# Second cross attention: the row maxima of four heads transposed together, and masked per head on the way back

### What does this kernel compute?

```python
def _L1_xattn_ref(q, k, v, q_norm_w, k_norm_w, w_out):   # 16 heads, 4 key heads, T = 512, head size 32
    ...
    q = q * cos + _rotate_half(q) * sin
    k = k * cos + _rotate_half(k) * sin
    qg = q.reshape(B, N_KV_HEADS, g, T, hd)
    scores = jnp.einsum('bgnqd,bgkd->bgnqk', qg, k) * scale
    causal = jnp.tril(jnp.ones((T, T), bool))
    scores = jnp.where(causal, scores, jnp.asarray(-1e+30, scores.dtype))
    attn = jax.nn.softmax(scores, axis=-1)
    out = jnp.einsum('bgnqk,bgkd->bgnqd', attn, v)
    ...
    return out @ w_out.T
...
x = x + jnp.tanh(g_xattn[0]) * _L0_xattn_ref(_layernorm(x, axis=-1), ctx_512, ...)
x = x + jnp.tanh(g_ffn[0]) * _L0_ffn_ref(_layernorm(x, axis=-1), ...)
x = x + jnp.tanh(g_xattn[1]) * _L1_xattn_ref(_layernorm(x, axis=-1), ctx_512, ctx_512, ...)
x = x + jnp.tanh(g_ffn[1]) * _L1_ffn_ref(_layernorm(x, axis=-1), ...)
```

### What does the change do?

One transpose for each query tile takes the parts of all four heads (8 columns) into 8 rows of one PSUM bank; four transposes and one bank fill make a group's rows, where sixteen transposes and two fills did. Each head's copy of qaT now has 8 rows behind the 96. ScalarE writes them with four copies of 8 x 512, one for each head, each with a scale per partition (tile own) that is 1 in that head's two rows and 0 in the others. kT's constant rows are 8 as well, and the second matmul contracts over 104 rows in place of 98. The first three copies count on a semaphore of their own (rows_read), the fourth on e_read, and TensorE waits for the copy of the head that it comes to. One semaphore is merged into another (winv_ready into w_scale_ready), and VectorE forms own once at the start.

```diff
--- before.py
+++ after.py
@@ -1470,7 +1470,7 @@
     inputs = g["inputs"]
     kaug, qaug, xk_ready, q_ready = prep.kaug, prep.qaug, prep.xk_ready, prep.q_ready
     khi2_ready, klo_ready, qlo_ready = prep.khi2_ready, prep.klo_ready, prep.qlo_ready
-    AUG, FULL = 3 * HD, 3 * HD + 2
+    AUG, FULL = 3 * HD, 3 * HD + 2 * GROUP
     ONE_PAIR = (1.0 + 15.0 / 8192.0) / 128.0
     QUERY_UNITS = [(0, 0, 4), (1, 0, 2), (1, 2, 2)] + [(i, n, 1) for i in (2, 3) for n in range(GROUP)]
     KEY_UNITS = [(k, n, 1) for k in (0, 1) for n in range(GROUP)] + [(2, 0, 2), (2, 2, 2), (3, 0, 4)]
@@ -1478,7 +1478,7 @@
     GROUPS = BATCH * KV_HEADS
     UNITS = GROUPS * PER
     SPAN = KV_HEADS * PER
-    ROWS_AT = (PER + 1, PER + 2)
+    ROWS_AT = PER + 1
     LAG = PER + 4
     WIDTH = [SEQ - k * P for k in range(TILES)]
     START = [GROUP * sum(WIDTH[:k]) for k in range(TILES)]
@@ -1508,6 +1508,7 @@
     psum = t("psum", [P, GROUP, WIDTH[1]])
     stage = t("stage", [P, STAGES, ROOM])
     wabs, wtot, winv = t("wabs", [P, NP]), t("wtot", [P, 2]), t("winv", [P, 2])
+    own = t("own", [P, GROUP])
 
     s_ps = [ps(f"c_s{k}", [P, SEQ], where=ph) for k in range(2)]
     e_ps = [ps(f"c_e{k}", [P, SEQ], where=ph) for k in range(3)]
@@ -1529,13 +1530,13 @@
     early_done, early_read = s("early_done"), s("early_read")
     tr_done, tr_read = s("tr_done"), s("tr_read")
     s_done, max_ready, nparts_ready = s("s_done"), s("max_ready"), s("nparts_ready")
+    rows_read = s("rows_read")
     e_done, e_read, psum_ready = s("e_done"), s("e_read"), s("psum_ready")
     av_done, av_read, den_done, rden_ready, expanded, attn_ready = (
         s("av_done"), s("av_read"), s("den_done"), s("rden_ready"), s("expanded"), s("attn_ready"))
     y_done, y_read = s("y_done"), s("y_read")
     w_loaded = [s(f"w_loaded{k}") for k in range(STAGES)]
-    wabs_ready, wtot_ready, wtot_done, w_scale_ready, winv_ready = (
-        s("wabs_ready"), s("wtot_ready"), s("wtot_done"), s("w_scale_ready"), s("winv_ready"))
+    wabs_ready, wtot_ready, wtot_done, w_scale_ready = s("wabs_ready"), s("wtot_ready"), s("wtot_done"), s("w_scale_ready")
     scaled_ready, clipped, w_ready = s("w_scaled"), s("w_clipped"), s("w_ready")
 
     def region(slot, k):
@@ -1568,9 +1569,8 @@
     for u in range(END):
         if 0 <= u - LAG < UNITS:
             EXP_FILL[u - LAG] = len(EXP_FILL) + len(ROWS_FILL)
-        for k in range(2):
-            if u >= ROWS_AT[k] and (u - ROWS_AT[k]) % PER == 0 and (u - ROWS_AT[k]) // PER < GROUPS:
-                ROWS_FILL[(u - ROWS_AT[k]) // PER, k] = len(EXP_FILL) + len(ROWS_FILL)
+        if u >= ROWS_AT and (u - ROWS_AT) % PER == 0 and (u - ROWS_AT) // PER < GROUPS:
+            ROWS_FILL[(u - ROWS_AT) // PER] = len(EXP_FILL) + len(ROWS_FILL)
 
     def exp_of(G, r):
 
@@ -1744,7 +1744,7 @@
             def row_parts(G):
                 dve.wait_ge(max_ready, (G + 1) * PER)
                 if G >= 2:
-                    dve.wait_ge(e_done, ROWS_FILL[G - 2, 1] + 1)
+                    dve.wait_ge(e_done, ROWS_FILL[G - 2] + 1)
                 last = small.mark(nc.vector.tensor_copy(nparts[:, G % 2, :, :, 0], nmax[:, G % 2, :, :]))
                 dve.wait_ge(step, last)
                 nc.vector.tensor_tensor(nparts[:, G % 2, :, :, 1], nmax[:, G % 2, :, :], nparts[:, G % 2, :, :, 0],
@@ -1786,13 +1786,15 @@
                 nc.vector.tensor_scalar(w1_scale[:, 1:2], den_ps[:, 1:2], 1.0 / (INTER * DIM), 1e-5,
                                         ALU.mult, ALU.max).then_inc(w_scale_ready, 1)
                 dve.wait_ge(w_scale_ready, 2)
-                nc.vector.reciprocal(winv[:], w1_scale[:]).then_inc(winv_ready, 1)
+                nc.vector.reciprocal(winv[:], w1_scale[:]).then_inc(w_scale_ready, 1)
 
             nc.vector.tensor_copy(mask[:], maskf[:]).then_inc(setup, 1)
             for k in range(EARLY):
                 if EARLY_BY[k] == "dve":
                     early_out(k)
             choices()
+            nc.vector.tensor_reduce(own[:], ident[:, AUG:FULL].rearrange("p (n c) -> p n c", n=GROUP), axis=AX, op=ALU.add
+                                    ).then_inc(setup, 1)
             for u in range(END):
                 if u < UNITS:
                     maximum(u)
@@ -1837,12 +1839,14 @@
                 act.wait_ge(tr_done, later(k))
                 nc.scalar.activation(turned_to(what, b), heads_of(tr_ps[:]), ACT.Copy).then_inc(tr_read, 1)
 
-            def rows_out(G, k):
-                fill = ROWS_FILL[G, k]
+            def rows_out(G):
+                fill = ROWS_FILL[G]
                 act.wait_ge(e_done, fill + 1)
-                h = G % KV_HEADS * GROUP + 2 * k
-                nc.scalar.activation(qaT[AUG:FULL, h:h + 2, :], row_ps[fill % 3][AUG:FULL, :].rearrange("p (h n) -> p h n", h=2),
-                                     ACT.Copy).then_inc(e_read, 1)
+                if G == 0:
+                    act.wait_ge(setup, 6)
+                for n in range(GROUP):
+                    nc.scalar.activation(qaT[AUG:FULL, G % KV_HEADS * GROUP + n, :], row_ps[fill % 3][AUG:FULL, 0:SEQ],
+                                         ACT.Copy, scale=own[AUG:FULL, n:n + 1]).then_inc(rows_read if n < GROUP - 1 else e_read, 1)
 
             def exponentials(u):
                 G, r = group(u)
@@ -1868,7 +1872,7 @@
 
             def scale_piece(q):
                 act.wait_ge(w_loaded[(NP + q) % STAGES], 16 * ((NP + q) // STAGES + 1))
-                act.wait_ge(winv_ready, 1)
+                act.wait_ge(w_scale_ready, 3)
                 which = 0 if q < GATES else 1
                 chunk = stage_of(NP + q)
                 nc.scalar.activation(chunk, chunk, ACT.Copy, scale=winv[:, which:which + 1], bias=MAGIC).then_inc(scaled_ready, 1)
@@ -1883,10 +1887,9 @@
             for u in range(END):
                 if 0 <= u - LAG < UNITS:
                     exponentials(u - LAG)
-                for k in range(2):
-                    G, r = group(u - ROWS_AT[k])
-                    if r == 0 and 0 <= G < GROUPS:
-                        rows_out(G, k)
+                G, r = group(u - ROWS_AT)
+                if r == 0 and 0 <= G < GROUPS:
+                    rows_out(G)
                 G, r = group(u - WEIGHED - TILES)
                 if r == 0 and 0 <= G < GROUPS:
                     weighed_out(G)
@@ -1958,16 +1961,14 @@
                                             start=False, stop=True)
                 last.then_inc(s_done, 1)
 
-            def rows(G, k):
-                fill = ROWS_FILL[G, k]
-                if k == 0:
-                    pe.wait_ge(nparts_ready, G + 1)
+            def rows(G):
+                fill = ROWS_FILL[G]
+                pe.wait_ge(nparts_ready, G + 1)
                 if fill >= 3:
                     pe.wait_ge(e_read, fill - 2)
-                for m in range(2):
-                    for i in range(TILES):
-                        at = m * SEQ + i * P
-                        last = nc.tensor.transpose(row_ps[fill % 3][AUG:FULL, at:at + P], nparts[:, G % 2, i, 2 * k + m, :], ident_h[:])
+                for i in range(TILES):
+                    last = nc.tensor.transpose(row_ps[fill % 3][AUG:FULL, i * P:(i + 1) * P],
+                                               nparts[:, G % 2, i, :, :].rearrange("p n c -> p (n c)"), ident_h[:])
                 last.then_inc(e_done, 1)
 
             def shifted(u):
@@ -1975,8 +1976,10 @@
                 b, grp = G // KV_HEADS, G % KV_HEADS
                 k, n, heads = KEY_UNITS[r]
                 fill = EXP_FILL[u]
-                if r == 0:
-                    pe.wait_ge(e_read, ROWS_FILL[G, 1] + 1)
+                if r < GROUP - 1:
+                    pe.wait_ge(rows_read, (GROUP - 1) * G + r + 1)
+                elif r == GROUP - 1:
+                    pe.wait_ge(e_read, ROWS_FILL[G] + 1)
                 if fill >= 3:
                     pe.wait_ge(e_read, fill - 2)
                 width = WIDTH[k]
@@ -2048,10 +2051,9 @@
                     pe.wait_ge(wo_loaded, 16)
                 if 0 <= u - LAG < UNITS:
                     shifted(u - LAG)
-                for k in range(2):
-                    G, r = group(u - ROWS_AT[k])
-                    if r == 0 and 0 <= G < GROUPS:
-                        rows(G, k)
+                G, r = group(u - ROWS_AT)
+                if r == 0 and 0 <= G < GROUPS:
+                    rows(G)
                 for k in range(EARLY, len(TURNS)):
                     if TURN_AT[k] == u:
                         turn(k)
```

### What does the profiler show before the change?

One profiled execution on the slowest core, in us unless ns is written; L12 is line 12 of the kernel. 1 busy time (PEld: TensorE's weight loads), 2 busy tenths in 40 slices (PEclk: granted clock), 3 DMA queues, 4 the chain that ended last, 5 costly groups with the idle time before them and its releaser, 6 DMA issues. The chain is left out here.

```text
span 805.9 us, 13636 instructions
## 1 busy us (share of the span) xinstructions
PE 655.1 (81%) x5140; PEld 360.5 (45%) x5174; DVE 641.9 (80%) x978; ACT 613.2 (76%) x813; POOL 381.4 (47%) x494
## 2 busy tenths in 40 slices
PE   8863276767748876679999998799999979999996
PEld 6431133334314432346555555456555544555553
DVE  3689999999999899887687578846655438999994
ACT  3787689999878998478886588649964626988885
POOL 0116516565587658366266136522211325666652
PEclk9977579899979998879999999899999989999999
DMA  8910220000000000532322012112210010001011
GB/s 302 406 18 0 82 75 2 0 1 1 1 0 1 0 1 1 182 97 72 102 88 87 1 37 73 50 37 77 80 41 1 2 37 1 27 27 40 27 40 52
DMA packets 21905, 43.72 MB, mean 54 GB/s; under 512 B 3920, under 2 KB 8528, under 8 KB 21072
## 3 DMA queue, kind: packets, MB, share of 16 engines
q1 hardware_dynamic: 21840, 42.85, 15.8%
HBM read 38.61 MB, written 4.19 MB: 53 GB/s over the span
## 5 line engine op out<-in xcount | busy, mean ns | idle before, releaser
L1740 DVE TENSOR_REDUCE c_nmax<-c_s 128x1 f32<-128x384 f32 (+3 forms) x176 | 108.5, 633 | 77.8 <-PE c_s L1957 77.6
L1857 ACT ACTIVATE c_probs<-c_e 128x512 f32<-128x512 f32 (+1 forms) x176 | 94.7, 559 | 51.1 <-PE c_e L1987 49.9
L1665 POOL TENSOR_TENSOR c_psum<-c_probs 128x1536 f32<-128x1536 f32 x16 | 56.7, 3541 | 134.0 <-ACT c_probs L1857 134.0
L1418 PE MATMUL b_y<-w2q,b_q2T 128*128 128x512 bf16 x254 | 70.7, 429 | 42.8 <-DVE b_q2T L1122 19.9
L1954 PE MATMUL c_s<-c_kT,c_qaT 96*128 96x128 f16 (+3 forms) x256 | 72.0, 314 | 22.5 <-DVE c_nmax L1740 21.3
L2306 PE MATMUL d_gu<-gateq,d_xqT 128*128 128x512 bf16 (+1 forms) x369 | 80.6, 360 | 2.8 <-issue 2.3
L1389 PE MATMUL b_up<-shared,b_xqT 128*128 128x512 bf16 x242 | 69.4, 407 | 3.5 <-ACT hidden L1284 2.4
L1985 PE MATMUL c_e<-c_qaT,c_kT 98*128 98x512 f16 (+3 forms) x256 | 68.9, 303 | 3.4 <-ACT c_qaT L1844 2.9
L1418 PEld LDWEIGHTS b_y<-w2q,b_q2T 128*128 128x128 bf16 x256 | 25.4, 106 | 79.1 <-issue 28.8
L1954 PEld LDWEIGHTS c_s<-c_kT,c_qaT 96*128 96x128 f16 x256 | 25.2, 100 | 67.9 <-DVE c_nmax L1740 45.8
L439 POOL TENSOR_TENSOR c_xsin<-c_xw,ssin 128x256 f32<-128x256 f32 x32 | 31.9, 1014 | 44.6 <-DVE c_xw L420 44.6
(11 more groups left out here) (245 smaller groups left out, 1839.6 us busy)
## 6 DMA issues: line engine op xcount, KB each, us to landing
c_stage<-in_gateT SPq DMA_DIRECT2D x16, 704.0 KB, 4.1
c_stage<-in_downT SPq DMA_DIRECT2D x6, 768.0 KB, 4.5
xs<-in_x SPq DMA_DIRECT2D x4, 1024.0 KB, 15.1
a_w1f<-in_w1T SPq DMA_DIRECT2D x2, 2048.0 KB, 17.1
hidden<-in_w2T SPq DMA_DIRECT2D x2, 2048.0 KB, 21.7
out<-xs SPq DMA_DIRECT2D x16, 256.0 KB, 2.0
b_ln_g<-in_ln_g SPq DMA_DIRECT2D x1, 1024.0 KB, 4.9
b_ln_b<-in_ln_b SPq DMA_DIRECT2D x1, 1024.0 KB, 7.1
```

Source lines behind the costliest of these rows:

```text
L1418: last = nc.tensor.matmul(y_ps[:], q2T[:, n % 2, c, :], w2q[:, c, :], start=(c == 0), stop=(c == IC - 1))
L1665: nc.gpsimd.tensor_tensor(psum[:], region(slot, 0)[:, :, P:], region(slot, 1), ALU.add).then_inc(psum_ready, 1)
L1740: nc.vector.tensor_reduce(nmax[:, G % 2, i, n:n + heads], s_ps[u % 2][:, 0:heads * (i + 1) * P].rearrange("p (n k) -> p n k", n=heads), ax ...
L1857: nc.scalar.activation(probs[:, G % 2, at:at + width], e_ps[fill % 3][:, 0:width], ACT.Exp).then_inc(e_read, 1)
```

### How long did it take before?

| what | value |
|---|---|
| time, median of 3 (lowest to highest) | 809.83 us (809.54 to 810.36) |
| profiled execution, first to last instruction | 805.9 us |
| profiled execution's own time | the page gives none beside the span |
| mean granted TensorE clock | 0.930 |
| busy, share of the span: TensorE, VectorE, ScalarE, GpSimd | 81%, 80%, 76%, 47% |
| copies of the maxima into qaT (ScalarE, line 1844) | 32, mean 1017 ns |
| exponentials (ScalarE, line 1857) | 176, mean 559 ns |

### What did the forecast say?

TensorE was taken to bound the second cross attention; about 92% of its 10.8 to 14.5 us saving, near 10 us, less 3 for ScalarE's longer block and VectorE, was given as -7.3 us: 802.5 us, between 797 and 810.

### What happened to the run time?

Faster: a run takes 0.76% less time than it did.

The changed kernel takes 803.98 us (803.45 to 806.55, 5 runs), the kernel before 809.83 us (809.27 to 812.46, 5 runs) beside it. The ratio is 0.9924, with a 95% interval of 0.9901 to 0.9947: faster by 0.76%, about 6 us.

A forecast was written before the change was run, and what follows sets the result against it.

The forecast's parts named there:

- the sum behind it: Second cross attention: near 10 us of TensorE's saving reaches the end, 3 us taken off, given as -7.3 us.
- TensorE is the bound, and 92% of the time taken off it reaches the end, about 10 us.: Second cross attention: TensorE sets the pace, busy 267.57 of 290.00 us; about 92% of its saving, near 10 us, counts.
- The size of the piece: TensorE's transposes: 12 of 16 per group go, 0.67 to 0.9 us per group, 10.8 to 14.5 us over 16 groups.
- had put these copies aside: ScalarE's copies of the maxima: ScalarE has room, and TensorE waited for them only 2.9 us in all.
- Four copies of 512 cost 2.0 to 2.4 us against 2.03, up to 0.4 us per group, and 3 us at the end with the rest.: ScalarE's row copies: up to 0.4 us more per group; 3 us off for the longer block and where VectorE leads.
- Ninety-six, 98 and 104 rows take the same.: Second matmul's contraction: eight rows instead of two do not lengthen it, since 96 and 98 already take the same.
- The block of four stalls TensorE, to 819 us.: Four copies ahead of ScalarE's exponentials free banks 1.4 us later per group; TensorE stalls, 819 us; chance of slower 0.15.

### Why was the prediction right in its time and wrong in its reason?

The forecast was 802.5 us, and 803.98 us was measured; but the sum behind it does not hold. The main cause of the gain is the place of the second half of the maxima in the loop, not the number of transposes: with nothing changed but that the second set of transposes and its copy follow the first at once, instead of one unit later, the kernel before took 802.37 us, a ratio of 0.9893 (0.9873 to 0.9913), which is 8.7 us of gain where the whole change has 6.2. The change has this move in it, since one transpose set for all four heads stands where the first set stood.

- **TensorE is the bound, and 92% of the time taken off it reaches the end, about 10 us.** This step failed. It rested on TensorE's busy share (267.57 of 290 us). Taking twelve of a group's sixteen transposes out of the kernel before gained 2.2 us (ratio 0.9973, 0.9962 to 0.9984) with the two sets a unit apart, and nothing that shows with the two sets together (803.10 us, ratio 0.9897, 0.9877 to 0.9918, against 0.9893 with sixteen). The size of the piece was right: the transposes' busy time between 350 and 640 us fell from 19.4 to 6.0 us with the change. What was wrong is that a busy engine was taken for one that sets the end. With the sets together, 192 transposes fewer in 16 groups are 10.6 us (an estimate from 1.05 us for sixteen in a row and 0.22 for one alone), but TensorE's busy time in the stage (the second cross attention) fell by 5.6 us only, and its idle time rose by 5.7. The rest of the 10.6 us came back in longer matmuls (321 against 314 ns in the mean for the scores matmuls) at a lower granted clock, 0.915 to 0.921 over four executions against 0.923 to 0.927 with sixteen transposes. The idle time rose mostly where the scores matmuls wait for VectorE's maxima, from 21.0 to 24.4 us. So what TensorE was spared went about half into waiting and half into slower matmuls; how much either costs at the end was not tried by itself. The Trainium skill, on the page "Perfetto Trace Analysis", section "Identifying the Most-Contended Engine", says that the matmul busy share is not a good measure of how close a kernel is to TensorE's roofline. No run here tests the roofline itself; what the runs show is that at 92% busy less work on TensorE brought no gain that shows.
- **What the forecast did not see: the second set moves one unit forward.** The diff says so in the line that sets where the rows stand (ROWS_AT). The forecast had put these copies aside, since TensorE's matmuls waited for them only 2.9 us in all; moved, they were worth three times that. In the kernel before, the second copy stood on ScalarE behind an exponential and in some groups behind a piece of the weights: in one group its transposes ended at 379.98 us and its copy started at 381.68. The first matmul of the next group needs that copy. Moved together, TensorE's wait on the copies (3.3 us on weight loads and 2.9 us on matmuls before) is gone from the list of waits. The stage is 7.6 us shorter with the move, 3.6 us of it in TensorE's idle time and 4.0 in its busy time, though the matmuls are the same; so the wait on the copies is not the whole of the gain, and by which way the rest comes is not shown. Moving the rows of the changed kernel one unit later, in turn, took back 3.2 us (808.11 us, ratio 0.9964, 0.9951 to 0.9977), though there the recorded wait on the copies did not grow, so the way in which that run loses is open too.
- **Four copies of 512 cost 2.0 to 2.4 us against 2.03, up to 0.4 us per group, and 3 us at the end with the rest.** The block measured 2.40 us, and its price at the end was 3.9 us: with two copies of 1024 in place of the four, the changed kernel took 801.17 us (ratio 0.9876, 0.9858 to 0.9895, against 0.9924). One copy takes 668 ns where 0.51 to 0.60 was read, but copies overlap, so the block was sized well. (10 us less 3 is 7.0, not the 7.3 of the sum.)
- **Ninety-six, 98 and 104 rows take the same.** Held as far as the rows go: the median of the matmul is 326 ns with 98 rows and 325 with 104.
- **The block of four stalls TensorE, to 819 us.** Did not come: the wait on the copies went from 2.9 to 2.3 us on the matmuls and from 3.3 to 1.2 on the weight loads.

The sum in the order in which one kernel turns into the other, by ratios: place -8.7 us; twelve transposes fewer, at that place, nothing that shows; one bank fill in place of two, with 104 rows, another 0.2% that the intervals do not tell from nothing; four masked copies for two, +3.9 us. That makes the 6 us. The share of the transposes hangs on the order: with one fill and four copies already there, issuing sixteen instead of four cost 3.7 us (808.48 us, ratio 0.9970, 0.9955 to 0.9985). In that run TensorE's busy time in the stage is 7.9 us longer than after the change and its idle time 4.0 us shorter. ScalarE's copies wait 10.3 us for the transposes, against 4.5 after the change, but TensorE's own wait on the copies is shorter (1.6 us in all against 3.5), so why the transposes cost there and not with two copies and two fills is open. So the forecast came out by luck, because two errors met: a gain of 10 us was booked for work that was worth little by itself, and one of 8.7 us was not seen.

### What carries over to other kernels?

When a diff merges two steps of a software pipeline, look first at where the merged step stands in each engine's order, and only then at how much work it saves: the two can be tried apart, and here moving alone gained at least as much as the whole change. Before booking time taken off a busy engine, look at what that engine waits for in the same stage; if it waits for results that depend on its own earlier output by way of another engine's queue, the saving can turn into waiting, and here the granted clock fell with it. A small copy that the next group's first matmul needs belongs ahead of long work that nobody waits for.

### What did the runs show of the hardware?

A clip on VectorE over 128 x 1408 in fp32, 0.90 us when alone, took 4.10 us when it was issued 0.5 us into a GpSimd addition of 3.87 us, and ended 0.74 us behind it; twelve clips moved by one unit came to 23.6 us in place of 13.4, and the kernel lost 6.6 us. The Trainium skill, on the page "SBUF — State Buffer", section "SBUF: two separate sides", says that GpSimd and those VectorE instructions that need the port pair shared by the two hold it by an exclusive lock for a whole instruction, so that the later one blocks until the first is done. The trace agrees: the clip is done about one clip's length (0.74 against 0.90 us) after the addition.

In these runs TensorE's granted clock was lower where it had less to do. Where twelve of a group's sixteen transposes were left out, beside copies of the same size, it lay between 0.915 and 0.921 in four executions, against 0.923 to 0.927 in four with sixteen; with the two sets a unit apart the means were 0.918 (12 executions) and 0.923 (27). At one place TensorE was busy 1.71 of 3.00 us and the next 3 us had 0.54 of the clock; with the transposes it was busy 2.13 of 3.00 us and the clock stayed at 1.00. Eight matmuls behind it took 1.92 us at the lower clock and 1.11 at the higher.
